# A mixture-of-experts dispatch whose indirect writes are waited for in rounds of eight

### Which function is being tuned?

```python
x = _layernorm(x)                                   # 4096 tokens of 128
gates = softmax(x @ router_w)                       # 8 experts
idx1 = argmax(gates); idx2 = argmax(gates without idx1)
pos1, pos2 = places in the experts' queues          # first choices first; capacity 1280
expert_in  = einsum('nec,nh->ech', dispatch, x)
hmid       = silu(expert_in @ w1 + b1)              # 128 -> 512
expert_out = hmid @ w2 + b2                         # 512 -> 128
out = einsum('nec,ech->nh', combine, expert_out) + 0.1 * shared_expert(x)
```

### What was edited?

Three writes may still be on their way, but now in rounds of eight: before write 8, 16, ..., 56 GpSimd waits for the last three writes, so that none is on its way; before the first three writes of a round it waits for nothing else, and before the other five for write n - 3 as it did. The result writes and the final wait of the dispatch are as they were.

```diff
-IN_FLIGHT, KEPT_BACK = 3, 16
+IN_FLIGHT, KEPT_BACK, ROUND_OUT = 3, 16, 8
...
                 for b in range(BATCH):
                     for c in range(CHUNKS):
                         tile = c * BATCH + b
-                        if n >= IN_FLIGHT:
+                        if n and n % ROUND_OUT == 0:
+                            for m in range(n - IN_FLIGHT, n):
+                                all_landed(m % IN_FLIGHT, s["dispatched"])
+                        elif n % ROUND_OUT >= IN_FLIGHT:
                             all_landed(n % IN_FLIGHT, s["dispatched"])
                         pool.indirect_dma_start(queue_in, bass.IndirectOffsetOnAxis(slot[:, n:n + 1], 0),
                                                 XN[:, tile * ROW:(tile + 1) * ROW], None,
```

### What did one profiled run look like?

How to read it: one execution, slowest core, us unless ns; L and a number is a source line. 1 busy time by engine, 2 the same in 40 slices (tenths; PEclk the granted TensorE clock), 3 DMA queues, 4 the chain that set the end, 5 groups by cost and what they waited for, 6 DMA issues and landing times. The chain is left out here.

```text
span 1074.2 us, 24091 instructions
## 1 busy us (share of the span) xinstructions
PE 997.3 (93%) x9444; PEld 820.9 (76%) x9444; DVE 546.3 (51%) x1595; ACT 456.0 (42%) x937; POOL 309.6 (29%) x306
## 2 busy tenths in 40 slices
PE   4999999999997999999998899999996999999990
PEld 2787887887885777777776668999985578999990
DVE  4555565555554455555553767546366733222225
ACT  5544344444421333333334866633332544444441
POOL 2211212122111111111111000013703176767765
PEclk9999999999998999999999999999996999999995
DMA  7900000000000000000000002000004013322235
GB/s 247 372 1 0 0 0 0 0 0 0 1 2 1 1 1 1 1 1 1 1 1 1 3 3 23 2 4 4 1 2 199 4 55 88 90 81 88 88 103 157
DMA packets 45063, 43.61 MB, mean 41 GB/s; under 512 B 10787, under 2 KB 39076, under 8 KB 44464
## 3 DMA queue, kind: packets, MB, share of 16 engines
q1 hardware_dynamic: 38496, 32.46, 9.9%
q0 software_dynamic: 4608, 8.37, 2.2%
q10 hardware_dynamic: 1872, 1.58, 0.5%
HBM read 22.41 MB, written 21.09 MB: 40 GB/s over the span
## 5 line engine op out<-in xcount | busy, mean ns | idle before, releaser
L672 PEld LDWEIGHTS moe_outp<-mixture_W,moe_hT 128*128 128x128 f32 x1024 | 124.2, 192 | 30.1 <-issue 30.1
L709 ACT ACTIVATE moe_hT<-moe_hid 128x512 f32<-128x512 f32 x128 | 76.5, 597 | 141.8 <-PE moe_hid L662 141.8
L772 DVE SCALAR_TENSOR_TENSOR xs<-moe_outp,moe_gates,xs 128x128 f32<-128x128 f32 x256 | 72.1, 344 | 107.7 <-PE moe_outp L672 107.7
L672 PE MATMUL moe_outp<-mixture_W,moe_hT 128*128 128x128 f32 x1024 | 124.5, 275 | 0.0
L662 PE MATMUL moe_hid<-moe_XT,mixture_W 128*128 128x512 f32 x256 | 123.4, 606 | 0.0
L288 POOL TENSOR_TENSOR attn_qd<-attn_qT,attn_qpow 128x512 f32<-128x512 f32 x32 | 54.5, 1702 | 204.9 <-DVE attn_qT L484 204.4
L1126 ACT ACTIVATE routed_hT<-routed_hid,routed_B 128x256 f32<-128x256 f32 x160 | 65.6, 470 | 81.2 <-PE routed_hid L1049 81.1
L968 POOL DMA_INDIRECT results<-routed_outs,routed_target x80 | 83.2, 1040 | 29.5 <-issue 16.4
L1061 PE MATMUL routed_outp<-routed_W,routed_hT 128*128 128x128 f32 x640 | 77.8, 275 | 0.0
L953 POOL DMA_INDIRECT queue_in<-routed_XN,routed_slot x64 | 63.5, 992 | 46.5 <-DVE routed_slot L1221 22.3
L1049 PE MATMUL routed_hid<-routed_cols,routed_W 128*128 128x256 f32 x320 | 75.8, 380 | 0.5 <-DVE routed_cols L1269 0.5
(11 more groups left out here) (257 smaller groups left out, 1983.8 us busy)
## 6 DMA issues: line engine op xcount, KB each, us to landing
queue_in<-attn_empty SPq DMA_DIRECT2D x8, 645.0 KB, 8.1
routed_rows<-queue_in SPq DMA_DIRECT2D x40, 129.0 KB, 2.3
results<-attn_zero SPq DMA_DIRECT2D x8, 512.0 KB, 9.0
routed_W<-m1w SPq DMA_DIRECT2D x2, 2048.0 KB, 10.1
xs<-x SPq DMA_DIRECT2D x8, 256.0 KB, 4.5
mixture_W<-m0w SPq DMA_DIRECT2D x2, 1024.0 KB, 6.7
routed_XN<-results SPq DMA_DIRECT2D x8, 256.0 KB, 4.8
routed_XT<-results SPq DMA_DIRECT2D x8, 256.0 KB, 4.2
```

Of the source, the lines that this page charges most:

```text
L672: mm = pe.matmul(outp[n % 3][:, b * P:(b + 1) * P], hT[n % 2][:, m * WIDE + b * P:m * WIDE + (b + 1) * P], W2[:, (e * HB + m) * P:(e * HB ...
L709: act.activation(hT[n % 2][:, m * WIDE:(m + 1) * WIDE], hid[(n * HB + m) % 3][:, :], act_fn).then_inc(s["act"], 1)
L772: last = dve.scalar_tensor_tensor(xb, outp[n % 3][:, b * P:(b + 1) * P], gates[i % 2][:, b * EXPERTS + e:b * EXPERTS + e + 1], xb, ALU.mul ...
```

### How long did it take before?

| what | value |
|---|---|
| time, median of 3 runs | 1076.84 us (1076.47 to 1077.87) |
| the profiled execution: own time, span | 1075.98 us, 1074.2 us |
| PE (TensorE matmul) busy | 997.3 us (93%) |
| DVE (VectorE) busy | 546.3 us (51%) |
| ACT (ScalarE) busy | 456.0 us (42%) |
| POOL (GpSimd) busy | 309.6 us (29%) |
| POOL, dispatch writes L953, 64 of them | 63.5 us busy, 992 ns each |
| POOL, result writes L968, 80 of them | 83.2 us busy, 1040 ns each |

### What was predicted before the run?

GpSimd was taken as the bound: seven drains make it 14 us later, of which VectorE's additions may hide 1 to 3 us, so 1076.8 + 13 = 1090 us, 8 times in 10 between 1084 and 1097.

### Faster or slower?

| what | before | after |
|---|---|---|
| time, median of 10 runs each | 1076.84 us (1074.84 to 1078.61) | 1086.13 us (1081.32 to 1088.86) |
| the profiled execution: own time, span | 1075.98, 1074.2 us | 1083.27, 1081.5 us |
| PE, DVE, ACT, POOL busy | 997.3, 546.3, 456.0, 309.6 us | 998.3, 546.3, 456.4, 308.8 us |
| dispatch writes, 64: busy, mean | 63.5 us, 992 ns | 63.7 us, 995 ns |

The account below looks back on a forecast made before the run.

Parts of the forecast that it names:

- GpSimd is what ends last where the change acts: Dispatch and result writes: GpSimd is the bound that ends last; its 80 result writes take 103.4 us with hardly a gap.
- The price of a drain: GpSimd's dispatch: each drain costs about 1.9 us at a median landing; the existing final drain shows 2.71 over the pitch.
- The dispatch 14 us longer: GpSimd's dispatch: seven drains add 13 to 19 us, taken as 14 because a few of today's stalls fall into them.
- TensorE's 2.7 us in hand: Group 16, sixteen kept buffers full: TensorE has about 2.7 us in hand when VectorE's wait delays freeing its output bank.
- an end of TensorE 11 to 12 us later: After VectorE's wait at group 16: TensorE ends 11 to 12 us later, GpSimd 14 us later.
- VectorE's additions hide 1 to 3 us of the lateness: End of the result writes: a last write, stretched to 6.26 us beside VectorE's 8.48 us of additions, may hide 1 to 3 us.
- The named way to no loss: Queue refills during drains; 0.3 us each, absorbed by some 2 us of late gaps plus TensorE slack; within 0.2%: chance 0.04.

### Why was the prediction right, and which step was mis-sized?

The main cause: seven drains make GpSimd's dispatch 11.7 us longer, and GpSimd must then still issue 80 result writes at 1.28 us each. It had almost no slack in that work (79 pitches of 1.28 us are 101.1 us, and from the first start to the last the writes took 103.4), so its last write lands later, and everything behind it (fetch, additions, store, 16.4 us) moves with it. A kernel with no drain, but with 11.6 us of fills of an unused table on GpSimd between the dispatch and the result writes, took 1085.52 us beside 1078.50 us of the kernel before. With three drains in place of seven the result writes started 6.6 us late, TensorE lost nothing, and the kernel was still 0.40% slower (1082.27 us beside 1078.50): the loss does not need TensorE.

Forecast were 1090 us, between 1084 and 1097; measured are 1086.13 us.

- That GpSimd is what ends last where the change acts: right. With the drains and 24 result buffers in place of 16, TensorE's last result was taken 2.7 us earlier and the time stayed at 1.0086 of the kernel before.
- The price of a drain, 1.9 to 2.7 us over the pitch: right; measured 2.27 us on average (3.55 us from the write before it to the write after it, less 1.28). The Trainium skill, "DMA: Bandwidth & Descriptors", section "Anatomy of one DMA — SWDGE (gpsimd) path", puts a GpSimd-issued DMA at about 2.0 us plus the bytes over 436 GB/s; for 128 rows of 129 floats that is an estimate of 2.15 us. The traces agree roughly, with a median of 2.4 us from issue to landing.
- The dispatch 14 us longer: measured 11.7. The drains cost 15.9 us, but the stalls and the final drain that the old pattern had shrank by about 4 us, more than the forecast allowed. This term was mis-sized, and it accounts for over half of the 4 us between 1090 us and the measured time.
- TensorE's 2.7 us in hand, and so an end of TensorE 11 to 12 us later: this step was wrong. Counted from the first dispatch write, its results ended 6.9 us later. The forecast gives no working for the 2.7 us; about that comes out if the bank that VectorE's next step frees is needed by the very next group. There are two such banks, so it is needed by the group after that, one group of 3.73 us later, and TensorE had about 6.4 us in hand. With three drains VectorE waited 6.30 us and TensorE lost nothing; with seven VectorE waited 10.12 us and TensorE was idle for 3.75 us. After this idle time the granted clock was at the lower of its two levels (1.2 GHz), and 16 matmuls took 3.62 us in place of 1.95; with 1.08 us of waiting for late rows that makes 6.5 of the 6.9 us. TensorE's end did not set the time, which is why the forecast survived the error.
- That VectorE's additions hide 1 to 3 us of the lateness: seen in the profiled executions (10.0 us between the last writes with the additions moved behind them, 8.2 us with them in place), not shown by the timed runs. GpSimd's own short waits for results near the end hid another 2 to 3 us, which the forecast left out of its sum: with the additions held back in both, its 80 writes ran from first to last in 104.2 us without the drains and in 101.6 us with them.
- The named way to no loss (drains of 0.3 us each, all absorbed): no drain was that short; the shortest cost 1.86 us over the pitch (3.14 from write to write), and the waits of some 2 us that it named near the end were there.

### What carries over to other kernels?

A wait that costs nothing while three transfers are in flight costs nearly a whole landing when it drains the queue (here 2.27 us over the pitch, beside a landing of 2.4); a drain already in the trace shows the price. Then ask what the delayed engine has still to do: an engine 29% busy over the kernel can be without slack in the last stage, and there its lateness goes through to the end, however much the busiest engine has in hand. Count a buffer's slack to the group that really reuses it: an error of one is a whole group, here 3.73 us.

### What did the hardware show beside this?

One of GpSimd's last writes is held until VectorE's run of 32 additions is over. In six profiles with the additions beside the writes, the held write took from 4.95 to 7.57 us (0.97 us is usual) and ended 0.84 to 0.86 us after the last addition; for instance 1056.45 + 7.57 = 1064.02 with the fills, where the additions ended at 1063.17. With the additions moved behind the writes none was held. The Trainium skill, "SBUF — State Buffer", section "SBUF: two separate sides", has VectorE and GpSimd share a port pair as an exclusive lock, which a VectorE instruction with two inputs in SBUF takes against a GpSimd instruction that reads SBUF. These additions have two such inputs, and an indirect write takes its row numbers from SBUF (`slot` and `target` in the kernel), so the hold agrees with that in kind; that this lock is what held the write, no run here shows. In the Trainium skill, "SBUF — State Buffer", section "A bandwidth-pool intuition that's wrong (but worth ruling out)", a GpSimd DMA beside a VectorE copy is blocked until some 0.115 us after VectorE's end. Here GpSimd's instruction ended 0.85 us after the last of 32 additions; this is the end of the instruction and not of the block, so the two figures need not be at odds. Also, with the change three writes (1053.86, 1055.13, 1056.41) passed at the usual pitch in the middle of the same additions before the fourth was held; in the other five profiles it was one or two. What picks the held write, no run here shows.

A stall of TensorE of 3.75 us was followed by a stretch with PEclk 0.57 over 4 us, so this idle time was paid for about one and a half times ((3.75 + 1.67) / 3.75). It is not always so. In the changed kernel with VectorE's additions moved behind the result writes, the same stall lasted 3.55 us, and the granted clock stayed at 1.00 (963.4 to 967.4):

```profile
963.45 2.02 PE L1064 MATMUL routed_outp<-routed_W,routed_hT 128*128 128x128 f32 x16 [3.55 <-DVE routed_outs L1281]
```

In the changed kernel with 24 result buffers a wait of only 2.33 us for late rows was followed by 3 us at the lower level (PEclk 0.50 from 925 to 928). So the length of the idle time alone does not tell whether the clock falls; what else does, no run here shows.
